# Stores and loads at the seams in another order, and the general way's blocks gathered inside two branches

## The chip, the cores and the metric

The kernel runs on one core of one Trainium2 chip. The metric is the device time of one execution in microseconds (us). Three runs of the kernel before took 1705.52, 1706.32 and 1709.78 us; their median is 1706.32 us.

## The reference, cut to what matters

A graph has 6250 nodes with 128 features each and 106250 directed edges, sorted by destination (one of them from each node to itself). Two networks run one after the other, each with a residual and a layer norm:

```python
def gnn(x):                                  # three layers
    for l in range(3):
        m = concatenate([x[src], x[dst], edge_attr], axis=1)
        m = m @ Wm[l].T + bm[l]
        x = leaky_relu(segment_sum(m, dst, num_segments=n_nodes), 0.01)
    return leaky_relu(x, 0.01)

def attention(x):
    h = x @ W
    a_src, a_dst = h @ att_src, h @ att_dst
    e = leaky_relu(a_src[src] + a_dst[dst], 0.2)
    alpha = softmax of e over the edges of one destination
    return segment_sum(alpha[:, None] * h[src], dst) + bias

x = layernorm(x + gnn(x))
x = layernorm(x + attention(x))
```

## The kernel before, in words

The nodes are padded to NB = 49 blocks of 128. A sum over edges becomes a product with a matrix of edge counts: for each destination block, 49 tiles of 128x128 say how many edges run from a source to a destination. Of every four destination blocks three use that dense matrix; the fourth gathers the rows of its edges (GT = 18 tiles of 128 edges) from a table in DRAM by indirect DMAs of GpSimd. There are 12 such blocks. Rows are held as a high and a low f16 half, so every count tile is multiplied twice.

The program is a chain of blocks. A block holds one instruction stream for each engine, and ends in a barrier of all engines. The ones that matter here:

1. prep (0 to 76 us): constants, keys of the edges, the first table.
2. count (77 to 545 us): builds the counts and does layer 0. Line 665.
3. layers, l = 0, 1, 2 (from line 998), each followed by a block of node steps (line 1719 on). Their loop has two ways: the fast one (`way(eng)`, a flag that each engine loads from SBUF) and a general one for unusual graphs. With these inputs the fast way is taken. In it the blocks of l = 0 and l = 2 and the three blocks of node steps do nothing: each engine loads the flag, jumps over the general code, and meets the others at the block's barrier. The block of l = 1 does layers 1 and 2 of the network (549 to 1219 us).
4. attention (from 1225 us, line 1921), with a flag of its own, `short`.
5. two more blocks (`gat_` at line 2311, `out_` at line 2534), which the fast way jumps over.

Inside the layers block the work goes by Q = 0..25: 13 groups of up to four destination blocks ("quads", q = Q % 13) for layer 1 (k = 1), then 13 for layer 2 (k = 2). For one Q, TensorE runs `group(Q)`: PC = 7 pieces of the counts (672 KB each, `piece`, loaded by SyncE's queue, line 1205) against the rows of seven source blocks each, line 1634. Into it are woven the products with gathered rows (`edge_sums`, line 1612, for quads 1 to 12) and, after piece c of the next group, one node step of the quad before (`node_step`: degrees at c = 0, `linear` at 1, `turn_rows` at 3, `turn_x1` at 5, `h_rows` at 6). ScalarE's `take(Q)` copies sums and products out of PSUM, VectorE's `node_steps` does the rest. There is one buffer per piece, so `read(Q, c)` waits until piece c of the quad before is used. The gathers of GpSimd (line 1064) for layer 1 wait until all of the table `ztab[1]` is stored, and there is one buffer per gathered tile, so a gather also waits for the products with its predecessor.

What sets the order around the change: SyncE's queue is in program order. In the layers block it issues seven reads for Q = 0 (line 1205), seven stores of the table (line 1226, 448 KB each), and only then the reads for Q = 1. At the end it issues the first four pieces of attention (line 1243), then stores the line `a_dst` to DRAM (47 blocks of it, line 1248), waits for it, reads its first 384 columns broadcast to all partitions (`row`, line 1250), then the next 5632 (line 1251), stores the last two quads of the weighted rows (line 1219), stores the line's last two blocks (line 1256), waits, and reads them back (line 1258). In layer 2 ScalarE, after it has taken a quad's sums, does the exponentials, waits for the stores of x1 and of h of the quad before (one semaphore for both, `last_stored`), and issues the load of x (line 1143) before it copies the product `y` (line 1145). Attention keeps its own pace: ScalarE makes steps from `row` (line 2240), VectorE splits the counts with them (lines 2076, 2079), TensorE multiplies (line 2191).

## Time and profile before

| | us |
|---|---|
| median of three runs | 1706.32 |
| lowest and highest | 1705.52, 1709.78 |
| the profiled execution, its own time | 1709.55 |
| span of its records | 1707.8 |

| engine | busy us | share of the span |
|---|---|---|
| TensorE, matmuls (PE) | 1484.0 | 87% |
| VectorE (DVE) | 1167.0 | 68% |
| GpSimd (POOL) | 1075.2 | 63% |
| ScalarE (ACT) | 848.5 | 50% |

Times inside the profile are counted from the span's start. The profiled execution took 1.75 us more than its span and 3.23 us more than the median. PE's share is an average over stages with different limits, so what an edit is worth has to be read in its own stage. PEclk is the granted clock of TensorE as a share of 2.4 GHz (0.5 is 1.2 GHz).

### The profile page before, as it was taken

How to read it: one execution, taken by the hardware profiler on the slowest of the kernel's cores; microseconds unless marked ns; L12 is line 12 of the kernel's file. 1: busy time of each engine (PE TensorE's matmuls, PEld its weight loads, DVE VectorE, ACT ScalarE, POOL GpSimd, SP SyncE). 2: the span in 40 equal slices, each digit the busy share in tenths (PEclk: the TensorE clock that was granted, in tenths of full speed). 3: DMA queues.
4: the chain of work that ended last, by engine and by line, in shares of the span. 5: the costliest groups of instructions: out<-in, count | busy, mean ns of one | idle time of the engine just before them, and what ended most of it. 6: DMA issues, size and time to landing. Idle time of an engine off the chain costs nothing. (4 is left out here: it accounts for less than half of the span.)

```text
span 1707.8 us, 30399 instructions
## 1 busy us (share of the span) xinstructions
PE 1484.0 (87%) x11517; PEld 1112.6 (65%) x11517; DVE 1167.0 (68%) x2471; ACT 848.5 (50%) x1748; POOL 1075.2 (63%) x970
## 2 busy tenths in 40 slices
PE   5388888988897899999898999997299999999995
PEld 4266777767675455555555555555188888888884
DVE  7799999999996411111112545545489999999996
ACT  3356666666665200000001222223488888888885
POOL 6378887888882377777737777673255566555650
PEclk9789999999898899999998999998599999999998
DMA  5356767766665989888687999994666676766661
GB/s 159 110 204 214 260 234 244 255 232 211 247 230 190 353 261 287 263 275 265 194 264 217 293 299 282 287 274 118 210 210 202 206 226 216 211 200 200 211 195 44
DMA packets 209448, 386.66 MB, mean 226 GB/s; under 512 B 22117, under 2 KB 179891, under 8 KB 204172
## 3 DMA queue, kind: packets, MB, share of 16 engines
q1 hardware_dynamic: 137280, 258.29, 46.1%
q0 software_dynamic: 39584, 107.06, 20.4%
q10 hardware_dynamic: 32428, 19.24, 3.7%
q8 instruction: 95, 1.56, 0.4%
q14 instruction: 61, 0.50, 0.1%
HBM read 299.21 MB, written 85.29 MB: 225 GB/s over the span
## 5 line engine op out<-in xcount | busy, mean ns | idle before, releaser
L1064 POOL DMA_INDIRECT shared<-rows_hi_lo,edge_pairs x432 | 429.5, 994 | 219.9 <-issue 118.6
L2191 PE MATMUL bank<-weighted,shared 128*128 128x258 f16 x2352 | 394.0, 274 | 0.0
L2191 PE MATMUL wide<-weighted,shared 128*128 128x258 f16 x1274 | 335.2, 274 | 35.0 <-DVE shared L2076 30.3
L2027 POOL DMA_INDIRECT acc<-weighted_rows,edge_pairs x188 | 220.0, 1170 | 205.3 <-issue 104.3
L2240 ACT ACTIVATE att_steps<-feat,steep_src 128x384 bf16<-128x384 f32 (+1 forms) x637 | 326.3, 590 | 37.9 <-DVE shared L2076 37.4
L904 ACT CAST count_stage<-wide 128x784 f16<-128x784 f32 x296 | 238.5, 812 | 149.1 <-PE wide L829 145.0
L868 PE MATMUL bank<-zs,count_stage 128*128 128x256 f16 x1813 | 250.7, 281 | 0.3 <-PE bank L846 0.3
L2191 PEld LDWEIGHTS bank<-weighted,shared 128*128 128x128 f16 x2352 | 229.9, 98 | 30.5
L829 PE MATMUL wide<-shared 128*128 128x196 f16 x1184 | 161.6, 264 | 66.6 <-DVE shared L738 65.3
L868 PEld LDWEIGHTS bank<-zs,count_stage 128*128 128x128 f16 x1813 | 180.1, 100 | 26.1 <-issue 0.5
L1634 PE MATMUL wide<-l_piece,weighted 128*128 128x384 f16 (+1 forms) x1092 | 185.2, 324 | 8.4 <-DMA l_piece<-counts 5.4
L1634 PE MATMUL wide<-l_piece,acc 128*128 128x384 f16 (+1 forms) x1092 | 186.8, 325 | 0.0
L688 POOL DMA_INDIRECT shared<-rows_hi_lo,edge_pairs x120 | 149.9, 1249 | 36.6 <-issue 35.1
L829 PEld LDWEIGHTS wide<-shared 128*128 128x128 f16 x1184 | 109.4, 103 | 96.1 <-DVE shared L738 88.6
L2191 PEld LDWEIGHTS wide<-weighted,shared 128*128 128x128 f16 x1274 | 123.0, 98 | 59.1 <-DVE shared L2076 33.0
L2076 DVE TENSOR_TENSOR shared<-shared,att_steps 128x1536 f16<-128x1536 f16 (+3 forms) x182 | 148.3, 815 | 15.6 <-PE bank L2191 12.5
L2079 DVE TENSOR_TENSOR shared<-shared 128x1536 f16<-128x1536 f16 (+3 forms) x182 | 149.8, 823 | 6.3
L1634 PEld LDWEIGHTS wide<-l_piece,weighted 128*128 128x128 f16 x1092 | 103.4, 100 | 77.8 <-issue 13.7
L1634 PEld LDWEIGHTS wide<-l_piece,acc 128*128 128x128 f16 x1092 | 104.8, 101 | 70.7 <-issue 15.1
L736 DVE TENSOR_TENSOR shared<-edge_keys,iota_pairs 128x1568 f16<-128x1568 f16 x148 | 143.2, 967 | 0.0
L738 DVE TENSOR_TENSOR shared<-edge_keys,iota_pairs 128x1024 f16<-128x1024 f16 x148 | 101.1, 683 | 0.0
L1145 ACT COPY feat<-wide 128x512 f32<-128x512 f32 (+2 forms) x26 | 14.6, 560 | 168.4 <-PE wide L1559 116.1
(300 smaller groups left out, 2078.4 us busy)
## 6 DMA issues: line engine op xcount, KB each, us to landing
...
```

Of the source, the lines that this page charges most:

```text
L688: pool.indirect_dma_start(edge_row(g, t), None, ztab[0], bass.IndirectOffsetOnAxis(ap=gpairs[:, LG[g], t, 0:1].bitcast(U32), axis=0)).then ...
L736: nc.vector.tensor_tensor(cols[:, v, :, :, :], key[:, 0, :, :].unsqueeze(2).to_broadcast([P, BG // 2, CW, 2]), iota2[:].unsqueeze(1).to_br ...
L829: mm = nc.tensor.matmul(wide[n % 2][:, g * 256:g * 256 + CW], lows[:, b % NV, m // 2, :, m % 2], cols[:, b % NV, m // 2, :, m % 2], start= ...
L868: mm = nc.tensor.matmul(got[:, 0:2 * D], stage[:, d % NS, b * P:(b + 1) * P], zs[:, b, :, :].rearrange("p k f -> p (k f)"), start=(b == 0) ...
L904: nc.scalar.copy(to[:, u, :, :, :], wide[u % 2][:].rearrange("p (g n) -> p g n", g=UG)[:, :, 0:CW].rearrange("p g (b w) -> p g b w", w=GW) ...
L1064: pool.indirect_dma_start(rows16[:, t, :], None, ztab[k], bass.IndirectOffsetOnAxis(ap=gpairs[:, j, t, 0:1].bitcast(U32), axis=0)).then_in ...
L1634: mm = nc.tensor.matmul(bank[v][:, d0 * P:z * P], halves[k][:, b, part, :], piece_of(c)[:, 0:z - d0, h * P:(h + 1) * P], start=(b == 0 and ...
L2027: pool.indirect_dma_start(edge_row(i).bitcast(I32), None, wtab, bass.IndirectOffsetOnAxis(ap=gpairs[:, j, t, 0:1].bitcast(U32), axis=0)).t ...
L2076: nc.vector.tensor_tensor(pos, p_in, steps[:, s % NV, 0:n, 0:hn, :].rearrange("p s b n -> p s (b n)"), ALU.min).then_inc(pos_ready, 1)
L2079: nc.vector.tensor_tensor(masks[:, s % NV, 1, 0:n, 0:hn, :].rearrange("p s b n -> p s (b n)"), p_in, pos, ALU.subtract).then_inc(rest_read ...
L2191: mm = nc.tensor.matmul(bank[2 * (d + 1) + kind][:, 0:2 * HE], masks[:, s % NV, kind, d, h, :], wh[:, b, kind * 2 * HE:(kind + 1) * 2 * HE ...
L2240: st = nc.scalar.activation(steps[:, s % NV, 0:n, h, :], row_q, ACT.Relu, bias=steep_src[:, b:b + 1], scale=STEEP)
```

## The change

Five things change, and nothing of the arithmetic.

1. The blocks of the general way (layers 0, 1, 2 and their node steps) now stand inside one `If` on the flag `fast`, taken by all engines; behind it stands one block `layer(1, merged=True)`, which holds the fast way alone. The block `gat_` stands inside an `If` on `short`. The semaphores of the prep block are cleared ahead of the count block, those of the count block ahead of the layers block.
2. At the start of the layers block SyncE stores four parts of the table, ScalarE the other three, behind its store of the degrees; SyncE's reads for Q = 1 stand between its stores.
3. In `take(Q)` of layer 2 the load of x stands right behind the copy of the sums and waits for the store of x1 alone (`last_stored` 16 q); the stores of h have a semaphore of their own (`h_stored`), for which the copy into `hrow` waits. The load for the last quad, once SyncE's, is ScalarE's too.
4. At the end of the layers block ScalarE stores both parts of the line. SyncE keeps the four pieces of attention and the read of 384 columns, and no longer waits for `last_stored` ahead of the pieces. The weighted rows of the last two quads (VectorE's `weigh_low`, SyncE's `keep_weighted`) and the read of the other columns of `row`, now one DMA, are in the attention block. TensorE waits for `low_ready` ahead of the last piece of attention's first quad. ScalarE's first `load(0)` comes behind its first three steps.
5. The wait for the output's last store moves from the end of attention to the block `out_`.

```diff
+                nc.clear_and_free_semaphores(own_sems[:n_prep])
                 block = c1.enter_context(nc.Block())
...
+        SP_STORES = 4
+        def keep_rows(eng, c, stored):
+            eng.wait_ge(lo_ready, c + 1)
+            eng.dma_start(ztab[1][c * PH * P:(c + 1) * PH * P, :].rearrange("(k p) f -> p k f", p=P),
+                          halves[1][:, c * PH:(c + 1) * PH, :, :].rearrange("p k h f -> p k (h f)")).then_inc(stored, 16)
...
-        for l in range(3):
+        def layer(l, merged=False):
...
+                if merged:
+                    nc.clear_and_free_semaphores(own_sems[n_prep:])
                 block = c1.enter_context(nc.Block())
...
-                                pool.wait_ge(ztab_out, 16 * (2 * PC + (NQA if k == 2 else 0)))
+                                pool.wait_ge(ztab_out, 16 * (PC + SP_STORES + (NQA if k == 2 else 0)))
+                                pool.wait_ge(line_out, 16 * (PC - SP_STORES))
...
                             act.dma_start(deg16, deg_row).then_inc(deg_ready, 16)
+                            for c in range(SP_STORES, PC):
+                                keep_rows(act, c, line_out)
...
                                 nc.scalar.copy(a_lines[part], bank[1][0:n, part * P:(part + 1) * P]).then_inc(line_ready, 1)
+                                act.wait_ge(line_ready, part + 1)
+                                act.dma_start(line_dram[b:b + n, :], a_lines[part]).then_inc(rest_in if part else line_out, 16)
...
+                                if k == 2:
+                                    if q:
+                                        act.wait_ge(last_stored, 16 * q)
+                                    act.dma_start(resid[:, a:z, :], x[rows, :].rearrange("(k p) f -> p k f", p=P)).then_inc(res_got, 16)
                                 if k == 2 and q == NQA - 1:
                                     keep_h(q - 1)
                                 if k == 2 and q:
                                     exponentials(q - 1)
-                                if k == 2 and q < NQA - 1:
-                                    if q:
-                                        act.wait_ge(last_stored, 32 * q)
-                                    act.dma_start(resid[:, a:z, :], x[rows, :].rearrange("(k p) f -> p k f", p=P)).then_inc(res_got, 16)
                                 act.wait_ge(y_ps, Q + 1)
...
                                 act.wait_ge(h_ps, q + 1)
+                                if q:
+                                    act.wait_ge(h_stored, 16 * q)
...
-                            act.wait_ge(last_stored, 32 * NQA)
+                            act.wait_ge(last_stored, 16 * NQA)
+                            act.wait_ge(h_stored, 16 * (NQA - 1))
...
                             for c in range(PC):
-                                sp.wait_ge(lo_ready, c + 1)
-                                sp.dma_start(ztab[1][c * PH * P:(c + 1) * PH * P, :].rearrange("(k p) f -> p k f", p=P),
-                                             halves[1][:, c * PH:(c + 1) * PH, :, :].rearrange("p k h f -> p k (h f)")).then_inc(ztab_out, 16)
+                                if c < SP_STORES:
+                                    keep_rows(sp, c, ztab_out)
+                                if c:
+                                    read(1, c - 1)
+                            read(1, PC - 1)
...
-                            sp.wait_ge(last_stored, 32 * (NQA - 1))
-                            sp.dma_start(resid[:, a:z, :], x[end.start * P:end.stop * P, :].rearrange("(k p) f -> p k f", p=P)).then_inc(res_got, 16)
...
-                            sp.wait_ge(line_ready, 1)
+                            sp.wait_ge(line_out, 16 * (PC - SP_STORES + 1))
                             sp.wait_ge(y_done, NQA - 1)
-                            sp.dma_start(line_dram[0:B_END, :], a_lines[0]).then_inc(line_out, 16)
-                            sp.wait_ge(line_out, 16)
                             sp.dma_start(row[:, 0:ND * P], line_all[:, 0:ND * P].partition_broadcast(P)).then_inc(row_in, 16)
-                            sp.dma_start(row[:, ND * P:B_END * P], line_all[:, ND * P:B_END * P].partition_broadcast(P)).then_inc(rest_in, 16)
-                            keep_weighted(NQA - 2)
-                            keep_weighted(NQA - 1)
-                            sp.wait_ge(line_ready, 2)
-                            sp.wait_ge(y_done, NQA)
-                            sp.dma_start(line_dram[B_END:NB, :], a_lines[1]).then_inc(line_out, 16)
-                            sp.wait_ge(line_out, 32)
-                            sp.dma_start(row[:, B_END * P:NP], line_all[:, B_END * P:NP].partition_broadcast(P)).then_inc(rest_in, 16)
...
                             src_ends()
-                            weigh_low(NQA - 2)
                             guard()
                             weigh_high(NQA - 1)
-                            weigh_low(NQA - 1)
...
+        def general():
+            return nc.If(nc.values_load(fast[0:1, 0:1], min_val=0, max_val=1) < 1)
+        with general():
+            nc.all_engine_barrier()
+            for l in range(3):
+                layer(l)
+                nodes_after(l)
+        layer(1, merged=True)
...
+                    keep_weighted(sp, NQA - 2)
+                    keep_weighted(sp, NQA - 1)
+                    sp.wait_ge(rest_in, 16)
+                    sp.dma_start(row[:, ND * P:NP], line_all[:, ND * P:NP].partition_broadcast(P)).then_inc(rest_in, 16)
                     for g in range(NS, NQA * PC):
                         read(g)
...
+                    weigh_low(dve, NQA - 2)
+                    weigh_low(dve, NQA - 1)
...
+                            if q == 0 and c == PC - 1 and k == 0 and kind == 0:
+                                pe.wait_ge(low_ready, 2 * NQA)
...
-                    load(0)
                     act.wait_ge(row_in, 16)
                     for m in range(NV):
                         make_step(0, m)
+                    act.wait_ge(h_stored, 16 * NQA)
+                    load(0)
...
-                    act.wait_ge(out_stored, 16 * (NQA + 1))
...
+        with nc.If(nc.values_load(short[0:1, 0:1], min_val=0, max_val=1) < 1):
...
```

Three places show it as instructions. The first is SyncE's queue at the start of the layers block, before:

```order
L1205 DMA l1_piece<-counts 128x3x896 x6
L1205 DMA shared<-counts 128x3x896
L1226 DMA rows_hi_lo_1<-weighted 128x7x256 x7
L1205 DMA l1_piece<-counts 128x3x896 x6
L1205 DMA shared<-counts 128x3x896
```

All seven stores stand between the reads of the two quads. Now (the piece's tile is called `layers_piece`):

```order
L1253 DMA layers_piece<-counts 128x3x896 x6
L1253 DMA shared<-counts 128x3x896
L1005 DMA rows_hi_lo_1<-weighted 128x7x256 x2
L1253 DMA layers_piece<-counts 128x3x896
L1005 DMA rows_hi_lo_1<-weighted 128x7x256
L1253 DMA layers_piece<-counts 128x3x896
L1005 DMA rows_hi_lo_1<-weighted 128x7x256
L1253 DMA layers_piece<-counts 128x3x896 x4
L1253 DMA shared<-counts 128x3x896
```

Two reads of the second quad now stand ahead of SyncE's last store; the three stores that are missing are ScalarE's.

The second is ScalarE between one quad's h rows (`hrow`) and the next quad's y (the copy into `feat`) in layer 2, before:

```order
L1164 COPY l_hrow<-bank 128x4x128
L1115 DMA table_h<-l_hrow 128x4x132
L1134 ACTIVATE src<-bank,unit 128x128
L1135 ACTIVATE src<-wide,unit 128x384
L1101 ACT_TABLE_LOAD
L1101 ACTIVATE l_e_q<-l_e_argument 128x4
L1102 ACTIVATE l_e_q<-l_e_argument 128x4
L1143 DMA shared<-in_x 128x4x128
L1145 COPY feat<-wide 128x512
```

The load of x (`in_x`) stands behind the exponentials, right ahead of the copy of y. Now:

```order
L1208 COPY layers_hrow<-bank 128x4x128
L1155 DMA table_h<-layers_hrow 128x4x132
L1176 ACTIVATE dst<-bank,unit 128x128
L1177 ACTIVATE dst<-wide,unit 128x384
L1181 DMA shared<-in_x 128x4x128
L1141 ACT_TABLE_LOAD
L1141 ACTIVATE layers_e_q<-layers_e_argument 128x4
L1142 ACTIVATE layers_e_q<-layers_e_argument 128x4
L1187 COPY feat<-wide 128x512
```

The load of x has moved ahead of the exponentials (`e_q`) and their table load.

The third is SyncE from the end of the layers block on, before:

```order
L1243 DMA shared<-counts 128x3x896 x4
L1248 DMA a_dst_line<-dst 47x128
L1250 DMA feat<-a_dst_line 128x384
L1251 DMA feat<-a_dst_line 128x5632
L1219 DMA weighted_rows<-weighted 128x4x259
L1219 DMA weighted_rows<-weighted 128x2x259
L1256 DMA a_dst_line<-dst 2x128
L1258 DMA feat<-a_dst_line 128x256
L1195 UNCONDITIONAL_BRANCH
L1259 UNCONDITIONAL_BRANCH
L1883 UNCONDITIONAL_BRANCH
```

Everything from the broadcast of 5632 columns to the line's last read stands ahead of the barrier, and line 1883 opens the next of three blocks that do nothing. Now (line 2038 opens the attention block):

```order
L1283 DMA shared<-counts 128x3x896 x4
L1287 DMA feat<-a_dst_line 128x384
L1243 UNCONDITIONAL_BRANCH
L1288 UNCONDITIONAL_BRANCH
L2038 UNCONDITIONAL_BRANCH
L1957 TENSOR_LOAD short
L1957 ISA x2
L2040 COMPARE_AND_BRANCH
L1021 DMA weighted_rows<-weighted 128x4x259
L1021 DMA weighted_rows<-weighted 128x2x259
L2050 DMA feat<-a_dst_line 128x5888
```

Six DMAs that stood ahead of the barrier are gone from there; three stand behind it, and the block at line 2038 follows the layers at once.

## Rows read from the trace of the kernel before

**Rows 1.** Busy time by stretch (`us, each engine, granted clock, DMA share, GB/s`).

```profile
551.00:575.00 24.00, 19.33 (x105) 11.23 (x104) 19.07 (x31) 14.01 (x11) 0.00 (x0) 0.84 1.05 348
575.00:601.00 26.00, 22.23 (x131) 12.89 (x132) 2.38 (x7) 1.06 (x2) 17.43 (x19) 0.87 1.04 361
600.00:850.00 250.00, 231.98 (x1570) 137.51 (x1568) 43.73 (x54) 22.54 (x43) 190.61 (x194) 0.99 0.84 259
875.00:1160.00 285.00, 265.01 (x1718) 159.64 (x1716) 133.62 (x514) 68.86 (x123) 205.82 (x205) 0.98 0.90 275
1230.00:1264.00 34.00, 33.95 (x288) 29.20 (x289) 26.57 (x35) 28.24 (x56) 26.98 (x24) 0.93 0.75 231
1235.00:1680.00 445.00, 439.47 (x3965) 383.78 (x3963) 415.75 (x811) 388.35 (x877) 245.47 (x210) 1.00 0.66 203
1700.00:1702.00 2.00, 0.00 (x0) 0.00 (x0) 0.00 (x0) 0.00 (x0) 0.00 (x0) 0.50 0.20 60
1704.00:1707.00 3.00, 0.00 (x0) 0.00 (x0) 0.00 (x0) 0.00 (x0) 0.00 (x0) 0.50 0.03 8
```

**Rows 2.** Timeline (`start, length, engine, line, operation, [idle <- releaser]`) at the first barriers.

```profile
75.36 0.23 DVE L556 TENSOR_SCALAR edge_at<-wide,lane 128x12 uint32<-128x12 f32 x1
...
76.91 0.20 DVE L756 CAST edge_local<-lane 128x12 f16<-128x12 f32 x1 [1.32 <-issue]
...
545.10 0.27 ACT L918 COPY feat<-bank 128x128 f32<-128x128 f32 x1 [0.42 <-PE bank L886]
...
549.46 0.20 DVE L1277 TENSOR_REDUCE unit<-row_norms 128x1 f32<-128x49 f32 x1 [5.60 <-PEq L1696]
```

**Rows 3.** Timeline at the start of the layers: stores, first gather, second quad.

```profile
554.74 16.20 SPq L1226 DMA_DIRECT2D rows_hi_lo<-weighted  x7
...
575.06 0.94 POOL L1064 DMA_INDIRECT shared<-rows_hi_lo,edge_pairs  x1 [49.62 <-DMA rows_hi_lo<-weighted]
...
578.77 3.70 PE L1634 MATMUL wide<-l_piece,weighted 128*128 128x384 f16 x11 [5.42 <-DMA l_piece<-counts]
```

**Rows 4.** Timeline of POOL at its second quad, and its waits from 600 to 860 us.

```profile
600.58 0.94 POOL L1064 DMA_INDIRECT shared<-rows_hi_lo,edge_pairs  x1 [3.33 <-PE bank L1612]
...
POOL shared L1064 <- PE bank L1612: 6.1, 10, 3.3
```

**Rows 5.** Waits of PE from 875 to 1180 us (`total, times, longest`).

```profile
PE bank L1567 <- DVE shared L1364: 4.7, 7, 1.5
```

**Rows 6.** Timeline of ACT in one quad of layer 2.

```profile
1023.60 0.39 ACTq L1143 DMA_DIRECT2D shared<-in_x  x1
...
1024.02 0.58 ACT L1145 COPY feat<-wide 128x512 f32<-128x512 f32 x1 [6.07 <-DMA table_h<-l_hrow]
```

**Rows 7.** Timeline at the end of the layers and the start of attention.

```profile
1195.32 0.42 DVE L1369 TENSOR_TENSOR shared<-shared,bank 128x256 f32<-128x256 f32 x1 [1.91 <-DMA shared<-in_x]
...
1203.02 1.29 DVE L1467 TENSOR_TENSOR weighted<-shared,weighted 128x512 f16<-128x512 f32 x2
...
1206.05 0.74 ACT L1107 CAST weighted<-shared 128x256 f16<-128x256 f32 x2 [2.30 <-DVE shared L1452]
...
1206.55 0.76 DVE L1467 TENSOR_TENSOR weighted<-shared,weighted 128x256 f16<-128x256 f32 x2
...
1218.77 0.34 SPq L1258 DMA_DIRECT2D feat<-a_dst_line  x1
...
1225.22 0.15 DVE L2043 TENSOR_SCALAR att_back<-unit_weights 128x1 f32<-128x1 f32 x1 [17.91 <-PEq L1696]
...
1229.03 0.96 DVE L2076 TENSOR_TENSOR shared<-shared,att_steps 128x1536 f16<-128x1536 f16 x1 [2.49 <-ACT att_steps L2240]
...
1268.58 1.31 ACT L2251 ACTIVATE shared<-feat,acc 128x128 bf16<-128x128 f32 x4
```

**Rows 8.** Issues of DMAs (`KB each, us to landing`): the broadcast of most of `row`.

```profile
feat<-a_dst_line SPq DMA_DIRECT2D x1, 2816.0 KB, 11.1
```

**Rows 9.** Timeline: the output's last store.

```profile
1699.64 0.54 ACTq L2304 DMA_DIRECT2D out<-att_nodes  x1
```

501 lines of the change are left out of this document (260 added, 241 removed).

## The prediction

> **What bounds the kernel now.** I read the slices of the page first, then the busy time by stretch, then the timeline at each barrier, and last the waits of the engines that are waited for. [rows 1] show four different kernels in one. From 551 to 601 us the DMA engines are full (share 1.05 and 1.04). From 600 to 850 us, in layer 1, PE is busy for 232 of 250 us, but the column to read is POOL's: its gathers take 0.94 us each and follow one another every 1.25 us, and PE waits for their rows. Once POOL begins its second quad at 600.58 it loses almost nothing: of its 6.1 us of waits for PE up to 860 us, 3.3 are that first one, the rest are under 0.4 us each [rows 4]. So layer 1 is as long as POOL's chain. In layer 2 (875 to 1160 us) PE is busy for 265 of 285 us and POOL for 206, in attention PE for 439 of 445 us: there PE sets the pace. Between the stages nobody works: at the barriers and while a DMA lands.
>
> **The barriers.** The dearest seam is the one from the layers to attention. The last arithmetic of the layers is done at 1206.05 + 0.74 = 1206.8 us on ACT and at 1207.3 us on DVE, but SyncE issues its last read at 1218.77 to 1219.1 us, because that read sits behind a store which sits behind the broadcast of 2816 KB (11.1 us, [rows 8]). Attention begins at 1225.2 us [rows 7]. A plain barrier with one flag loaded is in the trace once: DVE stops at 75.36 + 0.23 = 75.59 and goes on at 76.91, 1.3 us [rows 2].
>
> - Prep to count gains a clear of semaphores and one more barrier. From the end of the copy at 545.37 to 549.46 us there are 4.1 us for four barriers, one clear and two skipped blocks [rows 2]; less the plain one that is 2.8 us for three more, 0.9 us each. A clear skips no code, so it costs between 0.3 and 0.9 us. I take 0.6. **+0.6 us.**
> - Count to layers loses two skipped blocks and keeps the clear: now one plain barrier (1.3), one load of a flag with a jump over the general code (up to 0.9) and one barrier with the clear (up to 0.9), 3.1 instead of 4.1 us. Bounds: 2.2 us (0.5 for each of the last two) and 4.1 us (the jump is as dear as what it replaces). **-1.0 us**, between -1.9 and 0.
> - Layers to attention, below, needs one plain barrier, where 1219.1 to 1225.2 us are spent on four and three skipped blocks (1.5 us each).
>
> From 1704 to 1707 us, between the skipped blocks at the end, the DMA engines still move 24 KB (3 us at 8 GB/s, [rows 1]), though no transfer of the program is left: the jumps fetch code. The Trainium skill states that as a rule (Runtime: NRT & Kernel Launch, Instruction fetch mechanics): a taken branch whose target is not in the small window already loaded has to fetch its page by DMA first. By that rule the jump over the new, large `If` is no cheaper than one skipped block, which speaks against the change at count to layers and gives the upper bound of 4.1 us there; it costs nothing behind the layers, where the way left is a few instructions long.
>
> **The start of the layers.** In the row of 578.77 PE has waited 5.4 us for the first piece of the second quad, since SyncE issues it only behind seven stores (16.2 us, from 554.74) [rows 3]. With reads between the stores that wait goes. I give it nothing: what is late next is POOL. Its gathers start when the last store of the table has landed, 575.06 us, and 18 of them last 22.5 us, to 597.3; it then waits 3.3 us for PE, which used to be late. If PE is early, POOL's second quad starts at the start of the gathers + 22.5, so before's 600.58 is matched by gathers from 578.1 us.
> When do they start now? The DMA engines are full, so bytes count. From 551 to 575 us they move 24 x 348 = 8.35 MB [rows 1], which is the first seven reads (7 x 0.69 MB) and the seven stores (7 x 0.46 MB) and little else. Now two reads of the second quad stand ahead of SyncE's last store in the same queue: 2 x 0.69 MB at 390 GB/s (the reads alone ran a little above the mean of 361 in [rows 1]) are 3.5 us. 575.06 + 3.5 = 578.5, and the second quad starts at 601.0: **+0.4 us**. ACT's three stores add no bytes; ACT has nothing else to do between its copy of the degrees and the first sums of PE, which it takes some 10 us later. Bounds: no read gets ahead (575.06, so -3.0 us) and four get ahead (582, so +3.9 us).
> A rule of the Trainium skill bears on this (DMA: Bandwidth & Descriptors, Queues, rings and completion order): each DMA engine serves the queues that have work in turn. No row here shows two queues with stores at once. By it ACT's stores overtake and SyncE's fourth lands last, with the same sum.
>
> **Layer 2.** ACT stands for 6.1 us at the copy of y, behind a load of x that waits for the store of h [rows 6]. It now waits for the store of x1 alone, which was issued some 6 us before that of h and is in. The copy then comes as soon as y is in PSUM, some 2 us earlier. VectorE gets its turn by as much earlier, and PE no longer waits at `turn_rows` (L1567): 4.7 us over 7 quads, 1.5 at most [rows 5]. PE paces this stage, so all of it counts: **-4.7 us**. A shorter wait of PE in each quad, ahead of `linear`, hangs on the chain from `h_rows` through VectorE and stays. The load of x is issued ahead of the exponentials and costs ACT 0.4 us there; twelve times on the path would be 4.8 us, so the bound is +0.1; VectorE has to form `xd` first in that time, which covers it. The new wait for `h_stored` ahead of the copy of `hrow` (behind it VectorE's dot products and PE) looks at a store issued some 20 us before.
>
> **The end of the layers.** On SyncE's side the four pieces start some 5 us earlier, as the wait for the last stores of x1 and h is gone, ACT's store of the line no longer stands behind them in one queue, and the read of 384 columns has nothing but the pieces ahead of it (4 x 0.69 MB, 7 us at 390 GB/s): by my estimate it lands about 1203, and it holds up no barrier. ACT's load for the last quad comes early, so that DVE's wait of 1.9 us at 1195.32 shrinks to what PE's two transposes leave of it, 0.8: 1.1 us less for everything behind. The arithmetic then ends at 1206.8 - 1.1 = 1205.7 us, and a plain barrier leads to 1207.0 instead of 1225.2: **-18.2 us**. Bounds: the barrier costs 1.0 (-18.5) plus at best another 1 us because two `weigh_low` passes no longer stand in DVE's way (-19.5), or the read of the columns lands 3 us behind the barrier and the first step waits for it (-15).
> What moves behind the barrier must be hidden there. `weigh_low`: 1.29 + 0.76 = 2.05 us on DVE, which waits 2.49 us for the first steps anyhow [rows 7]. The two stores, the broadcast and the fifth piece on SyncE's queue: 0.8 + 3.0 + 0.7 = 4.5 MB, about 12 us at 375 GB/s, so in at 15 us behind the start; ACT needs the columns, and PE the fifth piece, some 23 to 32 us behind it. POOL's gathers wait for those stores and start some 9 us later than now; 22.5 us for the first 18 end at 32 us, and ACT first asks for them at 1268.58, 43 us behind the start. PE's wait for `low_ready` is over long before its seventh piece.
>
> **The end.** ACT issues the last store at 1699.64 to 1700.18 [rows 9]; the span ends at 1707.8. Its bytes move until 1702 [rows 1], and only then come the end of attention, two skipped blocks and their barriers, 5.6 us. Now the landing (2.0 us) lies beside the first barrier, and one barrier is gone (1.0). **-3.0 us**, between -1.3 and -4.3.
>
> **The sum.** 0.6 - 1.0 + 0.4 - 4.7 - 18.2 - 3.0 = -25.9 us. The profiled execution would go from 1709.55 to 1683.6, the median from 1706.32 to 1680.4, 1.5% less. The bounds add up to -33 and -11.
>
> **Rivals.**
> 1. The moved work is not hidden in attention (steps wait for the columns, the fifth piece is late, gathers late): for it speaks that 4.5 MB and POOL's gathers share the DMA engines in one stretch; against it the margins of 8 us and more. An 8 us wait once: 1688. Chance 0.12.
> 2. The start of the layers is worse: more reads get ahead of the stores, and POOL's chain slips by 4 to 8 us, which layer 1 cannot make up. For it: DMA share 1.05 until 601. Against: a read waits until PE has used the piece. 1686. Chance 0.12.
> 3. The seams and layer 2 give more (barriers at their lower bounds, DVE's earlier copies shorten PE's wait ahead of `linear` too, 0.5 us in each of 11 quads): 1672. Chance 0.08.
> 4. The other side: attention stays at 1.2 GHz through its first quad. PE's clock is at half while it idles at the seam and for its first 4 us or so; if DVE, now 2 us behind at the start, starves PE in each unit, the clock does not rise. The first quad's 34 us are nearly all at full clock (0.93), so this costs about 31 us: 1680.4 + 31 = 1711. It decides when DVE cannot catch up: it is busy for 26.6 of those 34 us against PE's 34.0 [rows 1], so it catches up 2 us within some 10. Chance 0.04.
> 5. The change doesn't do what it says: the barrier behind the layers waits for something else as long as before (a landing of x1 or h), and only layer 2 and the end give: 1706.3 - 8 = 1698. Nothing in flight at 1206 us is that slow. Chance 0.04. No change at all (1701 to 1711): 0.02.
>
> **How the numbers follow.** The forecast has 0.58: 1680.4, by itself between 1675 and 1686. For 8 in 10 the range takes in rivals 1 and 2 and part of 3: 1673 to 1691. What a measurement of this kernel can tell from no change is 0.3%, 5 us. Faster by more than that: 0.58 + 0.12 + 0.12 + 0.08 + 0.04 = 0.94, less 0.02 for sides of these that I may misjudge: 0.92. Within: 0.03. Slower: 0.05.
>
> **What would show it.** Right: less than 2 us between DVE's last instruction of the layers and its first of attention, and the latter about 18 us nearer to the former's start; no wait at `turn_rows`; no wait of PE for the second quad's pieces, yet POOL's second quad at nearly the old distance from the start of the layers; a wait of PE for gathered rows in its place. Wrong: a first gather 25 us behind the start of the layers or earlier, or 33 us and later (before: 25.7), an idle PE between 15 and 45 us behind the start of attention, or a clock of 0.5 there.

## The result and the profile after

The changed kernel takes 1699.18 us (median of 5 executions, 1697.99 to 1699.57) beside 1708.28 us for the kernel before (5 executions, 1705.52 to 1709.78): ratio 0.9944, 95% interval 0.9931 to 0.9957. It is faster by 9.1 us, 0.56%, and not by the 25.9 us that were forecast. The profiled execution takes 1698.5 us by its own time, 11.0 us less than that of before (1709.55). The span and the busy times from its page:

```profile
span 1696.6 us, 30209 instructions
PE 1487.3 (88%) x11517; PEld 1112.8 (66%) x11517; DVE 1166.2 (69%) x2471; ACT 850.2 (50%) x1749; POOL 1081.0 (64%) x970
```

The clearest reading is a table of landmarks. Each row is the distance between two instructions that stand in both timelines; the last column is what the prediction had for it (of its -4.7 and -18.2 us, 1.1 us at the last quad stands here with layer 2).

| stretch | before | after | difference | predicted |
|---|---|---|---|---|
| start to the end of the count stage (ACT's last copy) | 545.4 | 549.7 | +4.3 | +0.6 |
| to ACT's first scaling of the layers | 6.3 | 10.9 | +4.5 | -1.0 |
| to POOL's 19th gather (its second quad) | 48.9 | 55.9 | +7.0 | +0.4 |
| to the first gather of layer 2 | 279.5 | 278.1 | -1.5 | 0 |
| to VectorE's last operation of the layers | 327.2 | 321.8 | -5.3 | -5.8 |
| to VectorE's first of attention | 17.9 | 1.2 | -16.7 | -17.1 |
| to the issue of the last store | 474.4 | 473.7 | -0.7 | 0 |
| to the end of the execution | 9.9 | 7.3 | -2.6 | -3.0 |
| sum | 1709.55 | 1698.5 | -11.0 | -25.9 |

From layer 2 on, all came nearly as forecast. What is missing lies ahead of layer 2: the two rows at the start of the layers have +11.5 us where -0.6 was forecast, and a stage that the change hardly touches has +4.3 instead of +0.6.

**The start of the layers.** The timeline from the end of the count stage to the second quad's first edge products, all engines (start, length, engine, line, operation, idle before and its releaser):

```profile
549.42 0.27 ACT L920 COPY feat<-bank 128x128 f32<-128x128 f32 x1 [0.42 <-PE bank L888]
...
555.04 0.20 DVE L1309 TENSOR_REDUCE unit<-row_norms 128x1 f32<-128x49 f32 x1 [6.86 <-issue]
...
559.24 1.28 ACT L1124 ACT_TABLE_LOAD   x1 [9.55 <-issue]
560.54 1.04 ACT L1124 ACTIVATE weighted<-acc,unit 128x896 f16<-128x896 f32 x1
...
570.03 0.63 SPq L1005 DMA_DIRECT2D rows_hi_lo<-weighted  x1
571.90 7.18 SPq L1253 DMA_DIRECT2D layers_piece<-counts  x4
573.31 5.33 ACTq L1005 DMA_DIRECT2D rows_hi_lo<-weighted  x3
...
593.95 0.94 POOL L1099 DMA_INDIRECT shared<-rows_hi_lo,edge_pairs  x1 [65.85 <-DMA rows_hi_lo<-weighted]
...
603.48 0.62 PE L1636 MATMUL bank<-shared 128*128 128x128 f16 x8 [2.71 <-DMA shared<-rows_hi_lo,edge_pairs]
...
616.41 0.94 POOL L1099 DMA_INDIRECT shared<-rows_hi_lo,edge_pairs  x1 [0.31 <-PE bank L1636]
```

In [rows 2] VectorE went on 4.1 us behind the end of ACT's copy; now it is 5.4 us. The unit is known at 557.25 us, but ACT starts with a table load at 559.24 and scales at 560.54; before, it scaled 0.04 us behind the unit and needed no table. ACT's three stores follow the cast, from 573.31 to 578.64, and POOL's first gather is at 593.95: 15.3 us behind their last issue. In [rows 3] the gather came 4.1 us behind the last store's issue. The gather is 42.3 us behind the start of the layers, SyncE's first read at 551.61 (25.7 before, 29.2 forecast). In [rows 4] POOL waited 3.3 us for PE at its second quad; now it never waits for PE longer than 0.3 us, and PE waits for its rows: layer 1 is POOL's chain from there on, as the prediction had it, only from a second quad 15.8 us later. The two rows on that, of POOL's waits from 594 to 870 us and of PE's from 550 to 700 us (total, times, longest):

```profile
POOL shared L1099 <- PE bank L1636: 1.8, 6, 0.3
...
PE bank L1636 <- DMA shared<-rows_hi_lo,edge_pairs: 17.3, 7, 3.7
```

**Layer 2, the seam to attention, attention.** PE's waits from 888 to 1190 us no longer have the one at the transposes (`turn_rows`, 4.7 us in [rows 5]). The two that are left are these; the first, ahead of `linear`, is 15.6 us in the kernel before, so it stays, as forecast:

```profile
PE wide L1581 <- issue: 15.4, 11, 4.0
PE bank L1636 <- DMA shared<-rows_hi_lo,edge_pairs: 4.8, 1, 4.8
```

ACT's copy of y now waits for PE alone, where in [rows 6] it waited for the store of h:

```profile
1034.92 0.59 ACT L1187 COPY feat<-wide 128x512 f32<-128x512 f32 x1 [3.79 <-PE wide L1583]
```

The timeline at the seam, SyncE's issues and VectorE's operations:

```profile
1210.57 0.33 SPq L1287 DMA_DIRECT2D feat<-a_dst_line  x1
1216.16 0.18 DVE L1491 TENSOR_TENSOR weighted<-layers_e_column,weighted 128x4 f16<-128x4 f32 x1
1217.53 0.15 DVE L2085 TENSOR_SCALAR att_back<-unit_weights 128x1 f32<-128x1 f32 x1 [1.18 <-PEq L1042]
...
1219.68 1.03 SPq L1021 DMA_DIRECT2D weighted_rows<-weighted  x2
1220.75 0.89 SPq L2050 DMA_DIRECT2D feat<-a_dst_line  x1
```

Where [rows 7] have 17.91 us of idle VectorE, there are 1.18. The stores and the long broadcast now come behind the barrier, and PE, VectorE and ACT do not feel them. Attention's first 34 us and its 445 us by engine (columns as in [rows 1]) are for PE, VectorE and ACT those of [rows 1] to half a microsecond, at a clock of 0.95 and 1.00; POOL has 3 us less work in the first 34 us, since its gathers start later, and the DMA share there has risen from 0.75 to 0.94:

```profile
1222.00:1256.00 34.00, 33.84 (x292) 29.31 (x293) 27.00 (x36) 28.66 (x58) 24.04 (x21) 0.95 0.94 320
1227.00:1672.00 445.00, 439.45 (x3965) 383.82 (x3963) 415.82 (x812) 388.77 (x878) 252.44 (x215) 1.00 0.67 209
```

Attention begins 7.7 us earlier than in the kernel before, ACT's first steps stand 7.9 us earlier, and from 1245 us on (in the time of before) nearly every step of ACT, PE and VectorE 8.4 us, up to the last store, issued at 1691.23 us ([rows 9]: 1699.64). The span ends 5.4 us behind that instead of 8.1:

```profile
1691.23 0.54 ACTq L2351 DMA_DIRECT2D out<-att_nodes  x1
```

### The profile page after: what moved, and what is told of

The parts are those of the page before. It is cut to its first block and busy times, and to the rows that moved or that the text cites. A ratio compares the mean times of both kernels' runs of the same rounds, so it can differ in the third digit from the quotient of the medians.

```text
span 1696.6 us, 30209 instructions
## 1 busy us (share of the span) xinstructions
PE 1487.3 (88%) x11517; PEld 1112.8 (66%) x11517; DVE 1166.2 (69%) x2471; ACT 850.2 (50%) x1749; POOL 1081.0 (64%) x970
## 5 line engine op out<-in xcount | busy, mean ns | idle before, releaser
L1658 PE MATMUL wide<-layers_piece,weighted 128*128 128x384 f16 (+1 forms) x1092 | 184.5, 323 | 6.3 <-DVE weighted L1329 6.3
L1658 PE MATMUL wide<-layers_piece,acc 128*128 128x384 f16 (+1 forms) x1092 | 187.3, 326 | 0.0
L1658 PEld LDWEIGHTS wide<-layers_piece,weighted 128*128 128x128 f16 x1092 | 103.2, 99 | 75.1 <-issue 13.0
L1658 PEld LDWEIGHTS wide<-layers_piece,acc 128*128 128x128 f16 x1092 | 105.2, 101 | 72.0 <-issue 16.8
L1636 PE MATMUL bank<-shared 128*128 128x128 f16 x864 | 72.9, 226 | 36.3 <-DMA shared<-rows_hi_lo,edge_pairs 36.2
L1345 DVE TENSOR_TENSOR shared<-edge_local,iota_pairs 128x2560 f16<-128x2560 f16 x24 | 35.7, 1488 | 99.3 <-PE bank L1636 99.2
```

The costliest lines, as they stand in the source:

```text
L1658: mm = nc.tensor.matmul(bank[v][:, d0 * P:z * P], halves[k][:, b, part, :], piece_of(c)[:, 0:z - d0, h * P:(h + 1) * P], start=(b == 0 and ...
```

## The experiments

There were eighteen runs, in five groups; four of them repeat a kernel. The kernel before was run beside each group; its median moved between 1708.6 and 1714.3 us from chip to chip, so a ratio to it (95% interval) goes with each median. Two distances in each timeline separate the causes: from ACT's first scaling to POOL's first gather (23.4 us before, 33.4 after), and from the end of the count stage to POOL's 19th gather (55.2 before, 66.7 after). The first repeats well (23.3 to 23.5 us in five profiles with the start of before), the second less: 52.6 to 55.3 us in the same five, so 2 to 3 us of it in one profile say nothing. Where this text says when a queue moved a store, it is from the DMA packets in the trace: a store's packets have 512 bytes, those of a piece of the counts 1792.

### Who stores the table, and in which order

**Seven stores on SyncE, ahead of the reads** (the order of before inside the changed kernel):

```diff
-        SP_STORES = 4
+        SP_STORES = 7
...
-                                pool.wait_ge(line_out, 16 * (PC - SP_STORES))
...
-                            for c in range(PC):
-                                if c < SP_STORES:
-                                    keep_rows(sp, c, ztab_out)
-                                if c:
-                                    read(1, c - 1)
-                            read(1, PC - 1)
+                            for c in range(SP_STORES):
+                                keep_rows(sp, c, ztab_out)
+                            for c in range(PC):
+                                read(1, c)
```

> The changed kernel with the order of before at the start of the layers: all seven stores of the table on SyncE, ahead of every read of the second quad. Distance from ACT's first scaling of the layers to POOL's first gather: 23.4 us before, 33.4 us with the change. Both theories (Q: three stores sit on ScalarE behind a cast of 5.4 us and then share the DMA engines as a second queue; R: reads stand ahead of stores) expect 23 to 24.5 us again. PE then waits some 5 us for the first piece of the second quad. POOL's second quad starts 49 us behind the first scaling instead of 56, so the kernel gains about 7 us on the changed one: 1692. If the time stays at 1699, the late table was not what cost, and the layers are bound by something else.

Measured: 1686.04 us (0.9853, 0.9833 to 0.9873), 6 us less than forecast. Distances 16.2 and 54.3 us. SyncE's issues and POOL's gather in its timeline:

```profile
567.42 9.83 SPq L1005 DMA_DIRECT2D rows_hi_lo<-weighted  x7
...
581.28 2.83 POOL L1098 DMA_INDIRECT shared<-rows_hi_lo,edge_pairs  x1 [48.72 <-DMA rows_hi_lo<-weighted]
```

The gather comes even sooner behind the scaling than before; ACT is late here (4.9 us behind the unit), so by then more of the first quad's reads have gone through. Beside the changed kernel this order is worth 16 us in the later group where both ran side by side (1698.55 and 1682.62), and with it the rest of the change is worth about what the prediction gave to the whole.

**Seven stores on SyncE, reads between.** As the changed kernel, but `keep_rows(sp, c, ...)` for all seven `c` in SyncE's loop, none on ACT.

> The changed kernel with all seven stores on SyncE, but with the reads of the second quad between them as in the change. Theory Q (ScalarE's place and its own queue cost) expects the first gather 24 to 27 us behind ACT's first scaling and about 1693; theory R (reads ahead of stores cost, by their bytes and by the waits that SyncE stands in) expects 31 us or more and 1697 to 1702, since here six reads stand ahead of the last store.

Measured: 1693.93 us (0.9899, 0.9862 to 0.9936); distances 26.4 and 60.6 us. Reads ahead of the stores do cost, 6.3 us by the second distance against the kernel with none ahead (7.9 us by the medians); the changed kernel loses 12.4.

**Split as in the change, reads behind SyncE's four stores.**

> The changed kernel with the stores split as in the change (four on SyncE, three on ScalarE behind the cast), but every read of the second quad behind SyncE's four stores. SyncE is free of stores some 5 us earlier, so its reads fill the DMA engines before ScalarE's three are issued. Theory Q expects the first gather 31 us or more behind ACT's first scaling and 1697 to 1700; theory R expects 23 to 26 us and about 1692.

Measured: 1696.24 us (0.9933, 0.9906 to 0.9961); distances 33.5 and 67.7. With no read between SyncE's stores the whole loss is still there, so the two causes don't add up: with the split, the reads in between cost nothing more. ACT's three stores (first row) and POOL's gather:

```profile
571.76 5.29 ACTq L1005 DMA_DIRECT2D rows_hi_lo<-weighted  x3
...
592.49 0.94 POOL L1099 DMA_INDIRECT shared<-rows_hi_lo,edge_pairs  x1 [65.19 <-DMA rows_hi_lo<-weighted]
```

So with this seam it is the split that costs, and the cost has two halves: a late issue and a landing 15.4 us behind it. That the seam has a part in it shows further down.

**ACT's stores ahead of its cast:**

```diff
+                            for c in range(SP_STORES, PC):
+                                keep_rows(act, c, line_out)
                             nc.scalar.copy(deg_row, eaT[EA:EA1, :]).then_inc(scalar_made, 1)
                             act.wait_ge(scalar_made, 1)
                             act.dma_start(deg16, deg_row).then_inc(deg_ready, 16)
-                            for c in range(SP_STORES, PC):
-                                keep_rows(act, c, line_out)
```

> The changed kernel with ScalarE's three stores ahead of its cast of the degrees (5.4 us) and that cast's own store. They are issued some 4 to 5 us earlier. Theory Q in the form 'the cast is what makes them late' expects the first gather 4 to 5 us earlier (28.5 us behind ACT's first scaling) and 1695; in the form 'the second queue is served late' it expects a landing 15 us behind the issue all the same, so 2 to 5 us; theory R expects less than 1 us. The degrees arrive about 2 us later, for which PE's row sum may wait.

Measured: 1692.72 us (0.9883, 0.9855 to 0.9911); distances 23.7 and 56.7 us. ACT's last issue ends 10.3 us behind the first scaling instead of 18.1, 7.8 us earlier and not 4 to 5, since the issues themselves are quicker (3.71 us for the three instead of 5.33); the gather is 9.8 us nearer. It comes 13.4 us behind ACT's last issue and 8.4 behind SyncE's last store. The packets tell which landed last: ACT's ended at 582.8 us and SyncE's at 585.1, 0.6 us ahead of the gather. So with ACT's stores early, POOL waits for SyncE's fourth, which stands behind reads:

```profile
568.59 3.71 ACTq L1005 DMA_DIRECT2D rows_hi_lo<-weighted  x3
...
585.67 0.94 POOL L1099 DMA_INDIRECT shared<-rows_hi_lo,edge_pairs  x1 [53.96 <-DMA rows_hi_lo<-weighted]
```

### Why a store in the second queue lands late

What the DMA engines moved from 578 to 586 us in the changed kernel, by queue (packets, MB, share of the 16 engines; q1 is SyncE's, q10 ACT's):

```profile
q1 hardware_dynamic: 1377, 2.38, 77.4%
q10 hardware_dynamic: 1413, 0.71, 29.6%
```

The two queues get the same number of packets, but ACT's gets 23% of the bytes: its packets have 512 bytes, those of the reads 1792. SyncE's four stores were through at 576.4 us; the packets of ACT's three run from 577.2 to 592.8 us, 15.6 us for 1.38 MB, and 1.2 us behind the last of them POOL starts. The same count by packets shows in a profile where both queues carry stores: in the kernel before with the split start, shown further down, from 571 to 573 us:

```profile
q1 hardware_dynamic: 667, 0.35, 57.5%
q10 hardware_dynamic: 683, 0.34, 56.9%
```

Packets and bytes are shared evenly there, and ACT's queue gets 342 packets per us instead of 177.

**SyncE's other reads wait for ACT's stores:**

```diff
                                 if c < SP_STORES:
                                     keep_rows(sp, c, ztab_out)
+                                if c == SP_STORES:
+                                    sp.wait_ge(line_out, 16 * (PC - SP_STORES))
```

> The changed kernel, but behind its four stores SyncE waits until ScalarE's three have landed before it issues the other four reads of the second quad. In the changed kernel ScalarE's stores are issued 12.8 to 18.1 us behind its first scaling and land 15.3 us later, while the reads' queue moves 2167 packets and 3.04 MB and ScalarE's queue 1565 packets and 0.79 MB in ten microseconds: nearly as many packets, a quarter of the bytes. If that is the mechanism (theory P: both queues get packets in turn, and the stores' packets are of 512 bytes against 1.4 KB and more), the stores now land 4 to 6 us behind their last issue and the first gather comes 22 to 25 us behind the first scaling instead of 33.4. PE then waits for pieces, so the time may only fall to 1693 to 1697. If the landing still takes 11 us and more, theory P falls and the landing of a queue that ScalarE issues is slow by itself.

Measured: 1688.82 us (0.9875, 0.9846 to 0.9904), better than forecast; distances 21.7 and 56.7 us. The gather comes 6.6 us behind the last issue (575.53 + 2.41):

```profile
575.53 2.41 ACTq L1005 DMA_DIRECT2D rows_hi_lo<-weighted  x3
...
584.49 0.94 POOL L1099 DMA_INDIRECT shared<-rows_hi_lo,edge_pairs  x1 [53.94 <-DMA rows_hi_lo<-weighted]
```

and the packets of ACT's stores run from 578.9 to 583.4 us: 4.5 us instead of 15.6, with nearly no others beside them from 579.5 us on:

```profile
q10 hardware_dynamic: 2390, 1.21, 114.1%
```

That confirms that the stores landed late because of the reads beside them. In what shares the queues were served is shown by the counts above: packet for packet, not byte for byte. The Trainium skill says so (DMA: Bandwidth & Descriptors, Queues, rings and completion order: an engine goes round its queue rows and changes only at packet boundaries); the equal counts agree with it, but not how many of the profile's packets make up one turn. The prediction took from that rule that the queues are served in turn, and left out in which units.

**The same start in the kernel before** (four stores and reads on SyncE, three stores on ACT, nothing else changed):

> The kernel before with the change's start of the layers alone: SyncE keeps four stores with a read of the second quad behind each, ScalarE does the other three behind its cast; seams, layer 2 and the ends stay as before. Distance from the end of the count stage to POOL's nineteenth gather (its second quad): 55.2 us before, 66.7 with the whole change. Theory Q (ScalarE's stores are issued late and land some 15 us behind their issue) expects the last of them issued some 24 us behind the count's end, and so 62 to 63 us here: slower by 7 us, 1715 beside 1708. If instead the loss of the whole change comes only from ScalarE's late start at the new seam, this kernel is no slower than before.

Measured: 1717.38 us (1.0025, 1.0003 to 1.0046), so this part of the change alone makes the kernel slower, by 4 us, with an interval that ends just above nothing. By its trace the second distance is 57.5 us, 2 to 5 more than in the five profiles with the start of before, where I expected 62 to 63. ACT is not late here: counted from the end of the count stage its stores are issued 4.5 us earlier than in the changed kernel. The gather is 11.0 us behind the last of them, not 15: the packets of ACT's stores take 10.9 us (569.4 to 580.3), since for a part of that time they meet SyncE's own stores instead of reads. Both together are the 9.2 us by which the changed kernel is worse (66.7), and both go with the late ACT of the new seam: in the changed kernel SyncE's stores were through before ACT's began to move, and only reads were left beside them.

### The seam ahead of the layers

**The general way's layers left out.** The branch behind the count stage holds a barrier only; the inputs of this case don't take it. The jump over it is short, and the compiler's table load at ACT's first scaling is gone.

> The changed kernel with the general way's three layers left out (the branch holds a barrier only), so that the jump at the end of the count stage is short and ScalarE knows its table. From the count's end to PE's first matmul of the layers: 4.35 us before, 5.5 to 6.0 with the change; from the unit to ScalarE's scaling 0.04 and 2.4 to 4.9. If the long jump and the lost table state are what the seam costs, these become 4.0 to 4.6 and under 0.5, and the time is 3 to 6 us under the changed kernel's, 1693 to 1696. If the cost is the barrier and the clear of semaphores, 5.5 stays.

Measured: 1688.41 us (0.9852, 0.9804 to 0.9899), 5 to 8 us less than forecast. PE's first matmul is 1.9 us behind the count's end, less than in the kernel before (4.35), and ACT scales 0.03 us behind the unit:

```profile
551.10 0.27 ACT L920 COPY feat<-bank 128x128 f32<-128x128 f32 x1 [0.42 <-PE bank L888]
...
553.26 0.37 PE L1544 MATMUL wide<-ident,unit 128*1 128x128 f32 x1 [2.19 <-DVE unit L1309]
...
555.25 1.04 ACT L1124 ACTIVATE weighted<-acc,unit 128x896 f16<-128x896 f32 x1 [3.88 <-DVE unit L1322]
```

So the barrier and the clear of semaphores cost little, and what the seam gains with fewer of them (2.5 us at PE) the long jump takes back (3.7 us at PE, 3.3 us more at ACT). The queue q14, by its kind in the profile one of instructions, moves 7 packets in the first 18 us behind the count stage in both profiles of the changed kernel, 2 in both of the kernel before and 1 here (the first row is the changed kernel from 549.7 us on, the second this one from 551.4 us on):

```profile
q14 instruction: 7, 0.06, 1.0%
...
q14 instruction: 1, 0.01, 0.2%
```

The Trainium skill states that a taken branch to code that isn't loaded waits for a DMA (Runtime: NRT & Kernel Launch, Instruction fetch mechanics), and the packets agree. It also states that table loads are placed block by block (ScalarE activation tables: per-element evaluation and per-set limits, Table sets in the compiler and the runtime). The load of 1.28 us at ACT's first scaling, which is there with the long branch and gone without it, fits that; no run shows the compiler's reason.

This run also says more of the loss than the forecast asked for. It still has the split and the reads between, and yet its second distance is 56.2 us (66.7 in the changed kernel), the first 29.8. ACT scales 7.0 us earlier behind the count stage, and the packets of its stores take 11.9 us instead of 15.6. So the loss needs two things at once, by the second distance:

| | ACT on time | ACT late (2.8 to 4.9 us behind the unit) |
|---|---|---|
| seven stores on SyncE, ahead of the reads | 52.6 to 55.3 (five profiles) | 52.1 to 54.3 (four) |
| four on SyncE, three on ACT behind its cast | 57.5 (kernel before), 56.2 (this one) | 66.7, 67.0, 67.7 |

With the stores on SyncE the late ACT costs nothing here; with ACT on time the split costs 2 to 5 us in the kernel before; where ACT is late it costs 12 to 16. (The 56.2 us profit from an ACT that scales 2.5 us earlier than in the kernel before.) Either cure alone gives a ratio of 0.985 (0.9853 and 0.9854 for the stores, 0.9852 for the branch).

**An early copy on ACT**, `nc.scalar.activation(warm[:], ident[:, 0:1], ACT.Copy, scale=1.0)` ahead of its wait for the unit, in the kernel with seven stores on SyncE:

> The changed kernel with the seven stores on SyncE ahead of the reads (1686 us), and one more ScalarE operation, a copy of 128 numbers, ahead of its wait for the unit, so that its table load of 1.28 us and what stands ahead of it lie beside VectorE's work. ScalarE begins its scaling 2.4 to 4.9 us behind the unit in the five profiles with the change, at once before. If the time from the count's end to the layers' gathers hangs on ScalarE, its scaling starts 2 to 4 us earlier and the kernel gains as much (1682 to 1684). If the DMA engines, full of the first quad's reads, set when the table lands, the scaling starts earlier and the first gather does not: 1685 to 1687.

Measured: 1689.07 us (0.9844, 0.9793 to 0.9895), no difference to the kernel without it (0.9853 and 0.9854) that this wide interval could show. ACT begins its table load only at 564.90, 1.5 us after the unit is known (563.40), with nothing to wait for but its own instructions:

```profile
564.90 1.28 ACT L1122 ACT_TABLE_LOAD   x1 [9.30 <-issue]
566.20 0.20 ACT L1122 ACTIVATE layers_warm<-ident 128x1 f32<-128x1 f32 x1
```

**Reads held back until the unit is known** (`sp.wait_ge(scaled, 4)` ahead of `read(0, 0)`), in the same kernel:

> The changed kernel with the seven stores on SyncE ahead of the second quad's reads, and SyncE waits for the unit before its first read of the layers, so that the DMA engines are idle while the engines arrive from the jump. ScalarE begins to scale 2.4 to 4.9 us behind the unit in the kernels with the long jump, with 8 instruction packets in that stretch where the kernel before has 1 or 2. If the code of ScalarE comes late because it stands behind the reads (theory F), it now scales within 0.5 us of the unit; the time may rise all the same, since the first piece arrives some 4 us behind the unit: 1683 to 1690. If ScalarE is as late as before, the fetch takes that long by itself and reads have nothing to do with it.

Measured: 1691.97 us (0.9887, 0.986 to 0.9915). ACT's table load now starts before the unit (557.10) and the scaling 0.9 us behind it:

```profile
556.75 1.28 ACT L1123 ACT_TABLE_LOAD   x1 [7.53 <-issue]
558.04 2.90 ACT L1123 ACTIVATE weighted<-acc,unit 128x896 f16<-128x896 f32 x3
```

So most of ACT's delay comes with the reads that are under way; that it is its code that stands behind them fits the 7 packets, but the profile names no wait, so that part is argued and not shown. The cure costs more than it gives: the second distance is 57.8 us instead of 54.3, since pieces and stores come later.

**Some of the reads held back**, again with seven stores on SyncE: two reads ahead of the wait for the unit, and the stores ahead of the last two pieces; or three reads ahead, and the stores behind all seven.

> As the former, and SyncE issues two reads of the first quad, then waits for the unit, then reads three more, stores the seven parts of the table, and reads the last two pieces. ScalarE scaled 0.9 us behind the unit when no read was ahead of it and 2.4 to 4.9 when all seven were. If two reads (1.4 MB, some 4 us) are out of the way by the time ScalarE's code is fetched, it scales within 1.5 us of the unit, and the table needs no bytes of the last two pieces ahead of it: first gather 24 to 26 us behind the count's end instead of 28.8, second quad 50 to 52 behind it instead of 54.2: 1682 to 1684. If PE waits for the last two pieces or for the second quad's first, up to 5 us are given back: 1686 to 1689.

> As the kernel with seven stores ahead of the second quad's reads, with SyncE waiting for the unit behind its third read only; the other four follow, then the stores. By the bytes (4 reads and 7 stores, 5.9 MB at 375 GB/s, behind the unit) the table lands 16 to 18 us behind the unit if the stores are ready by then, 23 to 25 us behind it at the stores' own pace, and ScalarE starts its scaling 1 to 2 us behind the unit instead of 4.9. Expected 1683 to 1686; if three reads delay ScalarE's code as seven do, 1685 to 1688.

Measured: 1685.35 us (0.9857, 0.9827 to 0.9886) and 1683.72 us (0.9857, 0.9828 to 0.9885), beside 1682.62 us for the plain order in the same group. ACT scales 3.6 and 4.2 us behind the unit: two reads delay it as seven do, against the expectation. With two, PE waits 2.5 us for the sixth piece. Neither is worth having; ACT's late start does not bound the kernel once the stores are back on SyncE.

### The end of the layers

**The moved work put back ahead of the barrier** (in the kernel with seven stores on SyncE): the two `weigh_low` behind `weigh_high(NQA - 1)` in the layers, and on SyncE

```diff
                             sp.dma_start(row[:, 0:ND * P], line_all[:, 0:ND * P].partition_broadcast(P)).then_inc(row_in, 16)
+                            keep_weighted(sp, NQA - 2)
+                            keep_weighted(sp, NQA - 1)
+                            sp.wait_ge(rest_in, 16)
+                            sp.wait_ge(y_done, NQA)
+                            sp.dma_start(row[:, ND * P:NP], line_all[:, ND * P:NP].partition_broadcast(P)).then_inc(rest_in, 16)
```

> The changed kernel with the seven stores ahead of the reads (1686 us), and what the change moved behind the last barrier put back ahead of it: the two passes of weigh_low at the end of VectorE's layers, and on SyncE the last two stores of weighted rows and the read of the rest of the row, without waiting for their landing. By my reckoning attention starts some 3 us later (2.05 us of VectorE, then a store and a read to issue) and saves part of that in its first step: 1687 to 1689. The rest of the 16.7 us at this seam then comes from SyncE no longer waiting for landings (stores of the line behind the broadcast, and the broadcast itself). If this kernel is 10 us or more slower, the move itself was the gain.

Measured: 1688.3 us (0.987, 0.9841 to 0.9898). From layer 2's first gather to ACT's first step of attention it takes 325.9 us, beside 323.1 and 323.4 in two profiles of the same kernel without this edit: 2.6 us for the move, as far as one profile can tell (the same stretch takes 319.3 to 324.7 us in the thirteen with the new end of the layers whole). VectorE at the seam:

```profile
1203.44 0.15 DVE L2085 TENSOR_SCALAR att_back<-unit_weights 128x1 f32<-128x1 f32 x1 [2.85 <-issue]
```

What is left of the seam's gain, 14 us, is not the moved work. That it is SyncE's waits was not tested alone; it is what the issues show: in the kernel before SyncE waited for a store that stood behind the long broadcast; neither kernel here waits for anything behind it ahead of the barrier.

**Layer 2's edit alone, in the kernel before**, run twice (the load of x ahead of the exponentials with a wait for x1's store alone; the wait for h's store ahead of the copy of `hrow`):

> The kernel before with the edit of layer 2 alone: ScalarE issues the load of x ahead of the exponentials, waits there for the store of x1 alone, and waits for the store of h ahead of its copy of hrow. By my sum PE's wait at the transposes of the sums (4.7 us over 7 quads) goes, and 1.1 us at the last quad: 5.8 us, 1702 beside 1708. In the trace from the first gather of layer 2 to the last work of the layers: 327.2 us before, 320 to 322.1 in five profiles with the whole change; 321 to 322 expected. The rival (that stretch is shorter because of something else in the change, such as SyncE's free queue at its end) expects 325 to 327.

> The kernel before with the edit of layer 2 alone once more. Its first profile had 1157.5 us behind the end of the count stage against 1164.2 before, 6.7 us less, but its median was only 2.8 us lower (interval from 7.1 lower to 1.4 higher). If the count stage does not depend on the edit, the median is now 5 to 7 us lower, a ratio of 0.996 to 0.997, and 1157 to 1159 us follow the count stage. If any edit of this program costs the count stage some 4 us, the ratio is 0.998 to 0.999 again and that stage ends at 548 us or later.

Measured: 1709.11 us (0.9983, 0.9958 to 1.0008) and 1709.14 us (0.997, 0.9951 to 0.9989). From layer 2's first gather to the layers' last operation 322.6 and 322.9 us, against 327.2 and 327.1 in two profiles of before: 4.4 us, where 5.8 were forecast. PE's wait at the transposes (4.7 and 5.3 us in two profiles of before) is 0.9 us in one of these and gone in the other. The first comparison alone could not tell that from nothing, the second can (5.1 us).

### The count stage, which no edit touches

**Only the early clear and its barrier, in the kernel before:**

> The kernel before with the change's clear of semaphores and its barrier ahead of the count stage, and nothing else. The count stage ends at 545.4, 546.5 and 548.4 us in three profiles without that clear and at 547.2 to 555.6 (mean 551.4) in eight with it, and what differs is how long VectorE waits for gathered attributes (17 to 20 us against 20 to 27). If the clear, or another order of semaphores, is the reason, this kernel's count stage ends at 549 or later and its time is 3 to 5 us above before's. If the count stage only varies from run to run, it is within 2 us of before's median.

Measured: 1711.77 us (0.9999, 0.9981 to 1.0017). The clear costs nothing that shows, at most 3 us by the interval.

**The changed kernel again, and the one with seven stores on SyncE again,** in one group:

> The changed kernel itself once more. In its first profile the count stage, which the change leaves alone, ended 4.3 us later than in the profile of before. What follows that end takes 1164.2 us to the end of the execution before (1163.5 to 1165.8 in four profiles without the new seams) and 1148.8 with the change: 15.4 us less. Theory V (the end of the count stage varies by itself, 545.4 to 555.6 us in fourteen profiles) expects the median nearer to 15 us below before than the 9.1 of the first comparison: 1695 to 1699 beside some 1711, a ratio of 0.991 to 0.993. If the change makes the count stage slower, the ratio is 0.9945 again and the count stage ends at 549 or later.

> The changed kernel with all seven stores on SyncE ahead of the second quad's reads once more, for a tighter interval beside the other kernels of this call. 1135.4 us follow the end of the count stage, 13.4 us less than in the changed kernel: 1683 to 1687, a ratio of 0.985, and 12 to 14 us under the changed kernel on the same chip.

Measured: 1698.55 us (0.9944, 0.9922 to 0.9966) and 1682.62 us (0.9854, 0.9827 to 0.9881), with the count stage's end at 549.9 and 550.0 us. The distances repeat: 67.0 and 52.4 us to the 19th gather.

**The kernel before again:**

> The kernel before itself once more, for a second profile of its count stage. Its first profile ended that stage at 545.4 us, the lowest of 16; the same stage, left alone by every edit, ended at 546.5 to 555.6 us in the other fifteen, and VectorE's waits for gathered attributes (17.3 to 27 us) explain nearly all of the spread. If the count stage only varies, this profile ends it between 545 and 551 us, and the time less that end is 1164 us as before. If the kernel before is quicker there by itself, it ends under 546.5 again, with 17 to 18 us of waits for attributes.

Measured: 1711.74 us (0.9989, 0.9967 to 1.0011, a kernel against itself). Its count stage ends at 551.15 us, 5.8 us later than in its first profile:

```profile
550.88 0.27 ACT L918 COPY feat<-bank 128x128 f32<-128x128 f32 x1 [0.42 <-PE bank L886]
```

That is more than the 4.3 us in the table, so these can be chance. In six profiles of kernels with the old seams the stage ends at 545.4 to 553.6 us (mean 549.3), in fourteen with the new ones at 547.2 to 555.6 (mean 550.5), and VectorE's waits for gathered attributes in it, 17.3 to 27 us, largely go with it. But the medians do not quite agree: behind the count stage the changed kernel is quicker by 15.4 us in the first pair of profiles and by 13.5 in the means of three and two (before, before again and before with the early clear; the changed kernel twice), while both comparisons by time give 9.1 and 10.0. The 4 us between are not explained.

## Why the prediction was wrong

1. **The start of the layers, "+0.4 us", is the step that failed.** Together with the seam ahead of it (-1.0) it had to be -0.6 and was +11.5 (and more beside the second profile of before). The sum counted bytes up to SyncE's fourth store and said of ACT's three "they add no bytes; ACT has nothing else to do". The bytes are right, and beside the point: the three are issued behind a cast of 5.4 us, and in a queue of their own they get packets in turn with reads whose packets are 3.5 times as long. The prediction had SyncE's fourth store land last; its packets ended at 576.4 us, ACT's at 592.8. The late ACT of step 2 makes both worse: with ACT on time the same start costs 2 to 5 us. Nor was there a reserve to count on: the 3.3 us that POOL waited for PE, which the sum set against later gathers, are there in two of the five profiles with that start (25.5 and 25.7 us from the first to the 19th gather), and little of them in the others, the kernel's own second one among them (22.8 to 23.9). The sign named for this step being wrong, a first gather 33 us or more behind the start of the layers, is there: 42.3. Rival 2, the layers' start getting worse, had the right place and a part of the mechanism (reads ahead of stores: 6.3 us when alone) with a chance of 0.12 and a price of 4 to 8 us; the larger part was in no rival.
2. **Count to layers, "-1.0, between -1.9 and 0", was outside its bounds.** At PE +1.3 us, at ACT +4.5. The prediction had read from the trace that jumps fetch code, and used it only for an upper bound equal to the old price. The jump over the general layers costs more than the skipped blocks did: 3.7 us more than an empty branch, by the kernel without them. The table load on the joined path was not thought of, nor that an engine late here makes the split of the stores dear.
3. **Prep to count, +0.6:** nothing measurable. VectorE's idle time at that barrier is 1.32 us as in [rows 2], and the clear alone makes no difference in the time.
4. **Layer 2 and the end of the layers, -4.7 - 1.1 and -17.1:** -5.3 and -16.7. Right in the mechanism: the wait at the transposes is gone, and the seam is down to a plain barrier. That layer 2 is right to half a microsecond is partly luck: its edit alone gave 4.4 us of 5.8, and the same stretch with the whole change varies between 316.8 and 322.1 us. The moved work gave some 2.6 us of the seam. That 1.1 us belong to the last quad was not tested.
5. **Attention hides what is moved into it:** right. From 20 us behind its start PE, ACT and VectorE are 8.4 us ahead of before; only POOL's gathers in the first 40 us come no earlier, and they delay nobody. The clock of its first 34 us is 0.95, so rivals 1 and 4 fall, and with a seam of 1.2 us rival 5 too, though its 1698 was the number nearest to the time.
6. **The end, -3.0:** -2.6 by the execution's own time, -2.7 by the span. Right.
7. **No change in layer 1 beyond its start:** right (-1.5, within what repeats vary by, 277 to 282 us).

The forecast of 1680.4 us comes, to 6 us and less, near a kernel that wasn't the one forecast: with the seven stores left on SyncE the medians are 1686.04 and 1682.62 us. That is in part chance, since this kernel has ACT late at the seam, which the forecast had not. It beats both others, by 1.5% the one before.
